# Front transfers, bias rows, deviations, raw-row logits and new orders in a fused two-layer block

## The chip, the cores and the metric

The kernel runs on all 8 cores of one Trainium2 chip, as one program with no exchange between the cores. The metric is the device time of the slowest core in microseconds. Each core writes 256 of the 2048 rows of the output.

## The reference, cut to what matters

x is 4 x 512 x 128, the context 4 x 32 x 128. Two layers follow each other, each an attention over the context (16 heads of 8) and a block of experts, each added to x behind a gate:

```python
x = x + tanh(g_xattn[0]) * attention0(layernorm(x), context)   # q, k, v, softmax, @ Wo.T + bo
x = x + tanh(g_ffn[0])   * experts0(layernorm(x))              # see below
x = x + tanh(g_xattn[1]) * attention1(layernorm(x), context)   # @ W_o + b_o
x = x + tanh(g_ffn[1])   * experts1(layernorm(x))              # 16 routed, top 4, and 2 shared
# experts0: logits = xf @ Wr + br; S = softmax(logits); each of 8 experts takes
# the 256 rows of all 2048 with its highest S, so every core needs the logits of all rows
# mid = silu(tokens @ W_up + b_up); out = mid @ W_down + b_down; y[idx] += gate * out
# layernorm: (x - mean) / sqrt(var + 1e-5)
```

## The kernel before, in words

Each core computes attention 0 and the router of layer 0 for all 2048 rows, in four batches b = 0 to 3 of four tiles of 128 rows, its own 256 rows first. All that follows (experts 0, attention 1, experts 1) it does for its own two tiles only.

A stage is written `NAME:a:b`. Each engine has its own list of stages (`ORDER`, L89), written out by hand, and works through it in that order; semaphores join the engines. The stages of one batch, with the engine that does the main work: `LS` statistics of the rows on VectorE (L1013, L1016) and their deviation `rstd` on POOL (L437, L438, a power of -0.5); `LA` the normalised rows `XN` on VectorE (L388); `LN` their turn on TensorE (L673) and the copy to `XT` on ScalarE (L537); `Q` queries (L699; `Q_hi` L546, `Q_lo` L1029); `SM` scores for the maximum, one tile at a time (L713, L714), reduced on VectorE (L1039), and after the fourth tile the maxima `nm` (L1047, L1048); `NT` their turn (L723, copy L1054); `ST` the scores in four chunks (L737 to L743) with exponentials on ScalarE (L559); `PV` values and sums (L761, L765) with the inverse sums on ScalarE (L570, L572); `WG` the product `AT` on VectorE (L1062); `O` the output projection (L776) and its sum into `X` on VectorE (L1074, L1076). `LS:0:b` and `LN:0:b` are of the first layer norm, `1:b` of the norm before the router, `2:0` and `3:0` of those of layer 1. `M0` turns a mask into rows of `shift` (L1171). `K` and `V` are keys and values (L679, L690; L1178, L1182), `KS` and `KP` split the keys and place them by head (L377), KS and batch 0 on VectorE, `KP:0:1` to `KP:0:3` on POOL.

The output bias is added ahead of time: POOL computes `XB = X + bias` (stage `XB`, L456), which VectorE adds to the projection. `OP` are POOL's preparations: OP:4 the gate times `wo` and the bias, OP:1 the gate times the second bias, OP:5 the issue of two DMAs for the expert weights, OP:0 the keys of layer 1, OP:3 and OP:2 the low parts `wup_lo` of the expert weights (L491, L484).

The router: `R0` logits (L784, then L1188 to L1192 on VectorE, exponential L611), `RP` probabilities, `TT` their turn into the table `TAB`, `CN` counts of own rows against rivals, `RK`, `RR`, `P1` ranks and first pivots, `C1` counts against these, `H1`, `P2`, `C2`, `H2`, `SE` the second round and the selection. `UP0` and `DN` are the products of experts 0, `BD` their sum. `KW` are idle products on zeros (L874), which compute nothing; each of these stages waits for a signal of its own (pivots, deviations and the like). `XL` splits the rows for the expert products; `R1`, `GA`, `TG`, `SG`, `UP1`, `DN1`, `FA` are experts 1.

A PSUM bank serves many stages in TensorE's order: `may_fill` waits until all uses before have been read, `is_full` and `is_read` are the other sides (`bank_uses` counts the uses). Bank `PQ` serves K, Q, O, R0, H1, H2, SE and R1.

All transfers but three go from SP's queue in the order EARLY (identity, keys), QUERY (query and value weights, biases on rows), the whole first mask, MASKING, X of batches 1 to 3, LATE, expert weights. X of batch 0 goes from ScalarE's queue, the two of OP:5 from POOL's.

Of the kernel before, what the change touches and what calls it, by code (L numbers as in the profile page):

```python
# [69 lines left out]
W_PARTS = [W_COLS[_n][0] for _n in ("ident", "wq0", "mask_rows", "wo0")] + [NW]  # L70
# [20 lines left out]
        K:0:0 KW:0:0 LN:0:0 Q:0:0 V:0:0 KW:1:0 SM:0:0 SM:1:0 LN:0:1 Q:0:1 SM:2:0 SM:3:0 V:1:0 NT:0:0 SM:0:1 ST:0:0 K:1:0  # L91
        SM:1:1 PV:0:0 SM:2:1 SM:3:1 LN:0:2 O:0:0 NT:0:1 Q:0:2 ST:0:1 LN:1:0 SM:0:2 SM:1:2 R0:0:0 PV:0:1 LN:0:3 SM:2:2
        UP0:0:0 UP0:1:0 TT:0:0 O:0:1 UP0:3:0 TU:0:0 UP0:2:0 SM:3:2 Q:0:3 UP0:4:0 NT:0:2 SM:0:3 ST:0:2 PV:0:2 RR:0:0
        UP0:5:0 LN:1:1 UP0:6:0 SM:1:3 O:0:2 UP0:7:0 SM:2:3 UP0:9:0 UP0:8:0 SM:3:3 R0:0:1 UP0:11:0 UP0:10:0 LN:1:2 NT:0:3
        ST:0:3 R0:0:2 PV:0:3 TT:0:1 DN:0:0 TT:0:2 O:0:3 DN:2:0 DN:4:0 DN:1:0 LN:1:3 R0:0:3 DN:3:0 DN:6:0 TT:0:3 DN:5:0
# [1406 lines left out]
```

## Time and profile before

| | |
|---|---|
| time, median of 3 runs | 159.26 us (158.64 to 161.29) |
| the profiled execution | 157.96 us |
| its span (slowest core, core 3) | 156.2 us |
| spans of the cores | 153.0 to 156.2 us |
| busy | TensorE 113.9 us, VectorE 103.6, ScalarE 54.7, POOL 37.0 |
| moved | 8.09 MB |

The span goes from the first to the last instruction of the slowest core; the execution's own time is 1.8 us longer. In the profile PE is TensorE's matmul, PEld its load of weights, DVE is VectorE, ACT ScalarE, POOL GpSimd, SP the engine that issues most DMAs. L12 is line 12 of the kernel before. An engine that waits isn't busy, but an instruction that has started and can't go on counts as busy.

### The profile page before, as it was taken

How to read it: one execution, taken by the hardware profiler on the slowest of the kernel's cores; microseconds unless marked ns; L12 is line 12 of the kernel's file. 1: busy time of each engine (PE TensorE's matmuls, PEld its weight loads, DVE VectorE, ACT ScalarE, POOL GpSimd, SP SyncE). 2: the span in 40 equal slices, each digit the busy share in tenths (PEclk: the TensorE clock that was granted, in tenths of full speed). 3: DMA queues.
4: the chain of work that ended last, by engine and by line, in shares of the span. 5: the costliest groups of instructions: out<-in, count | busy, mean ns of one | idle time of the engine just before them, and what ended most of it. 6: DMA issues, size and time to landing. Idle time of an engine off the chain costs nothing. (4 is left out here: it accounts for less than half of the span.)

```text
span 156.2 us, 1902 instructions; the slowest of 8 cores (153.0 to 156.2 us)
## 1 busy us (share of the span) xinstructions
PE 113.9 (73%) x586; PEld 71.8 (46%) x586; DVE 103.6 (66%) x318; ACT 54.7 (35%) x112; POOL 37.0 (24%) x52
## 2 busy tenths in 40 slices
PE   0607953049967999629998799998869489269993
PEld 0204721035444557316546566867627144147672
DVE  5159499999287778899999765657678150446342
ACT  3401111003351539398447674401144205025500
POOL 1130459996053400007800300030002100100000
PEclk9999999556996999975899999999999999955999
DMA  3999767980000000000000000000000000000001
GB/s 65 245 268 324 207 171 178 284 267 0 0 4 0 0 0 0 0 0 6 2 0 0 0 0 4 0 0 0 0 0 2 2 4 0 0 0 0 0 4 34
DMA packets 7481, 8.09 MB, mean 52 GB/s; under 512 B 454, under 2 KB 6670, under 8 KB 7439
## 3 DMA queue, kind: packets, MB, share of 16 engines
q1 hardware_dynamic: 6271, 6.41, 15.2%
q0 software_dynamic: 672, 1.29, 2.9%
q10 hardware_dynamic: 528, 0.26, 0.7%
q8 instruction: 5, 0.08, 0.2%
q14 instruction: 5, 0.04, 0.1%
HBM read 7.83 MB, written 0.13 MB: 51 GB/s over the span
## 5 line engine op out<-in xcount | busy, mean ns | idle before, releaser
L559 ACT ACTIVATE PT<-bank 128x512 f32<-128x512 f32 (+1 forms) x20 | 11.1, 555 | 24.5 <-PE bank L743 19.7
L437 POOL TENSOR_SCALAR vare<-mv 128x4 f32<-128x4 f32 (+1 forms) x10 | 2.5, 251 | 70.8 <-DVE mv L1016 70.8
L1039 DVE TENSOR_REDUCE mx<-bank 128x16 f32<-128x512 f32 x18 | 12.0, 682 | 8.0 <-PE bank L714 7.9
L388 DVE TENSOR_SCALAR XN<-X,mv,rstd 128x128 f32<-128x128 f32 x36 | 12.8, 419 | 4.9 <-issue 4.9
L537 ACT ACTIVATE XT<-bank 128x512 f32<-128x512 f32 (+1 forms) x10 | 5.5, 551 | 25.4 <-PE bank L673 25.4
L673 PE MATMUL bank<-W,XN 128*128 128x128 f32 x36 | 7.5, 319 | 8.8 <-DVE XN L388 8.6
L737 PE MATMUL bank<-Q_hi,K_hi 128*128 128x512 f32 (+1 forms) x20 | 13.3, 664 | 0.0
L723 PE MATMUL bank<-W,nm 128*32 128x128 bf16 x18 | 2.2, 254 | 13.3 <-DVE nm L1048 13.3
L874 PE MATMUL bank<-idle 128*128 128x512 bf16 x40 | 11.7, 436 | 0.0
L812 PE MATMUL bank<-wdn,MID 128*128 128x256 f32 (+1 forms) x48 | 11.2, 382 | 0.0
L673 PEld LDWEIGHTS bank<-W,XN 128*128 128x128 f32 x36 | 4.8, 147 | 13.1 <-issue 6.4
L438 POOL TENSOR_TENSOR rstd<-vare,minus_half 128x4 f32<-128x4 f32 (+1 forms) x10 | 9.7, 974 | 0.8
L1013 DVE BATCH_NORM_STATS2 stats<-X 128x6 f32<-128x128 f32 x36 | 7.9, 279 | 2.9 <-DMA X<-in_x 2.7
L456 POOL TENSOR_TENSOR XB<-X,W 128x512 f32<-128x512 f32 (+1 forms) x5 | 5.7, 1164 | 16.4 <-DVE X L1085 16.4
L713 PE MATMUL bank<-K_hi,Q_hi 128*128 128x512 f32 x18 | 9.2, 540 | 0.6 <-ACT Q_hi L546 0.6
L699 PE MATMUL bank<-XT,W 128*128 128x512 f32 (+1 forms) x10 | 6.9, 784 | 3.3 <-DVE Q_lo L1029 1.9
L812 PEld LDWEIGHTS bank<-wdn,MID 128*128 128x128 f32 (+1 forms) x48 | 8.7, 190 | 1.0
L738 PE MATMUL bank<-Q_hi,K_lo 128*128 128x512 f32 (+1 forms) x20 | 8.7, 433 | 0.0
L739 PE MATMUL bank<-Q_lo,K_hi 128*128 128x512 f32 (+1 forms) x20 | 8.6, 428 | 0.0
L723 PEld LDWEIGHTS bank<-W,nm 128*32 128x32 bf16 x18 | 1.3, 108 | 14.4 <-issue 13.3
L1048 DVE SCALAR_TENSOR_TENSOR nm<-mx,nm 128x64 bf16<-128x64 f32 (+1 forms) x5 | 7.4, 1490 | 0.2
L714 PE MATMUL bank<-W,shift 128*128 128x512 bf16 x18 | 7.5, 419 | 0.0
(189 smaller groups left out, 263.3 us busy)
## 6 DMA issues: line engine op xcount, KB each, us to landing
wdn<-in_w_down SPq DMA_DIRECT2D x2, 512.0 KB
W<-in_weights SPq DMA_DIRECT2D x1, 975.5 KB, 14.2
X<-in_x SPq DMA_DIRECT2D x3, 256.0 KB, 10.7
TAB<-in_w_up SPq DMA_DIRECT2D x1, 682.0 KB, 9.0
wup_hi<-in_w_up POOLq DMA_DIRECT2D x1, 682.0 KB, 8.3
wup<-in_w_up SPq DMA_DIRECT2D x1, 576.0 KB, 7.0
wdn<-in_w_dn SPq DMA_DIRECT2D x1, 576.0 KB, 8.2
wup_hi<-in_w_up POOLq DMA_DIRECT2D x1, 576.0 KB, 8.7
```

The source lines that it names most:

```text
L388: eng.tensor_scalar(XN[:, n % DEPTH, j, :], X[:, t, :], mv[:, t, 0:1], rstd[:, t:t + 1], ALU.subtract, ALU.mult).then_inc(xn_done[n], 1)
L438: pool.tensor_tensor(rstd[:, t], vare[:, t], minus_half[:, 0:ln_tiles(a)], ALU.pow)\
L559: act.activation(PT[:, n % 2, c, 0:s], bank[k][:, 0:s], ACT.Exp).then_inc(read_out[k], 1)
L673: ins = pe.transpose(bank[TP][:, 128 * j:128 * j + 128], XN[:, n % DEPTH, j, :], ident)
L713: pe.matmul(bank[k][:], Q_hi[:, n % DEPTH, t], K_hi[:, at, :], start=True, stop=False)
L737: pe.matmul(o, K_hi[:, at, r], Q_hi[:, n % DEPTH, 0:s], start=True, stop=False)
L738: pe.matmul(o, K_lo[:, at, r], Q_hi[:, n % DEPTH, 0:s], start=False, stop=False)
L739: pe.matmul(o, K_hi[:, at, r], Q_lo[:, n % DEPTH, 0:s], start=False, stop=False)
L812: ins = pe.matmul(bank[k][:, 2 * D * (g % 2):2 * D * (g % 2) + 2 * D], MID[0:rows_in, NF * g + f, 128 * j:128 * j + 128], wdn[0:rows_in, f ...
L874: pe.matmul(bank[k][:], idle[:, 0:128], idle[:], start=True, stop=True)
L1013: ins = dve.bn_stats(stats[:, t0 + j, :], X[:, t0 + j, :])
L1039: dve.tensor_reduce(mx[:, t0 + j, :], bank[k][:].rearrange("p (h k) -> p h k", h=H), AX_X, ALU.max)\
```

## The change

Seven things are changed together.

1. *Front transfers.* The weights are laid out anew: `wq0` is in EARLY, the bias of the first values stands beside their weights, and `rows` (the output biases, the router's bias, the other value bias) is at the head of LATE. X of batches 0 and 1 both go from ScalarE's queue. From SP's queue go EARLY, the mask of batch 0 alone, the 32 partitions of `mask_rows` that aren't zero (VectorE clears the others), the values' part, MASKING, the masks of the other batches, X of batches 2 and 3, LATE.
2. *Bias as row products.* `XB` is gone. POOL splits both biases once into three bf16 rows (`split_biases`, in place of OP:1), and TensorE begins every `O` with a product of `one_rows` and these rows over all columns of the bank; the projections add to it. VectorE adds the bank to `X` itself.
3. *Deviations on ScalarE.* `LS:0:0`, `LS:0:1`, `LS:1:3` and `LS:2:0` stand in ScalarE's list: a logarithm and an exponential. The six others stay on POOL.
4. *Router logits from raw rows.* For batches 1 to 3 of the second norm there is no `LA`: TensorE turns `X` itself, multiplies with router weights whose columns are centred once (`WR`), and VectorE multiplies the logits by `rstd` before it adds the bias.
5. *Idle products* wait only for their bank, and stand at other places: 34 in all, 40 before.
6. *Semaphores* for the parts of the transfers.
7. *Orders.* All four lists are new.

```diff
-W_PARTS = [W_COLS[_n][0] for _n in ("ident", "wq0", "mask_rows", "wo0")] + [NW]
+W_PARTS = [W_COLS[_n][0] for _n in ("ident", "wv0", "shift_rows", "rows")] + [NW]
...
+        K:0:0 V:0:0 KW:4:3 LN:0:0 Q:0:0 KW:8:17 SM:0:0 LN:0:1 Q:0:1 SM:1:0 SM:2:0 SM:3:0 V:1:0 SM:0:1 SM:1:1 NT:0:0
+        SM:2:1 ST:0:0 SM:3:1 K:1:0 PV:0:0 NT:0:1 LN:0:2 O:0:0 Q:0:2 ST:0:1 LN:1:0 WR:0:0 SM:0:2 SM:1:2 R0:0:0 LN:0:3
+        PV:0:1 UP0:0:0 KW:2:63 SM:2:2 TT:0:0 O:0:1 UP0:1:0 TU:0:0 UP0:3:0 KW:4:77 Q:0:3 UP0:2:0 SM:3:2 SM:0:3 UP0:4:0
+        NT:0:2 ST:0:2 SM:1:3 UP0:6:0 PV:0:2 UP0:5:0 SM:2:3 RR:0:0 SM:3:3 LN:1:1 O:0:2 UP0:8:0 UP0:7:0 LN:1:2 UP0:10:0
+        UP0:9:0 R0:0:1 UP0:11:0 NT:0:3 R0:0:2 ST:0:3 TT:0:1 PV:0:3 DN:0:0 TT:0:2 O:0:3 DN:1:0 LN:1:3 DN:4:0 R0:0:3
+        DN:2:0 DN:5:0 TT:0:3 DN:6:0 H1:0:0 DN:3:0 DN:7:0 H2:0:0 SE:0:0 BD:1:0 KW:3:32 KW:6:23 LN:2:0 Q:1:0 SM:4:0 SM:5:0
+        KW:3:45 NT:1:0 ST:1:0 PV:1:0 O:1:0 LN:3:0 R1:0:0 KW:4:55 UP1:0:0 TG:0:0 UP1:1:0 SG:1:0 SG:0:0 UP1:2:0 SG:3:0
...
+        K:0:0 LS:0:0 LN:0:0 LS:0:1 Q:0:0 LN:0:1 Q:0:1 ST:0:0 PV:0:0 K:1:0 LN:0:2 Q:0:2 ST:0:1 WR:0:0 LN:1:0 LN:0:3
...
+        UP0:11:0 R0:0:1 ST:0:3 R0:0:2 TT:0:1 PV:0:3 TT:0:2 LN:1:3 LS:1:3 R0:0:3 TT:0:3 C2:0:0 BD:1:0 LS:2:0 LN:2:0 Q:1:0
...
+        LS:0:0 LS:0:1 LA:0:0 M0:0:0 KS:0:0 V:0:0 LA:0:1 LS:0:2 Q:0:0 M0:0:1 SM:0:0 LS:0:3 SM:1:0 SM:2:0 Q:0:1 SM:3:0
+        SM:0:1 SM:1:1 NT:0:0 SM:2:1 M0:0:2 V:1:0 SM:3:1 LA:0:2 NT:0:1 WG:0:0 O:0:0 LS:1:0 Q:0:2 LA:1:0 LA:0:3 M0:0:3
+        SM:0:2 SM:1:2 R0:0:0 XL:1:0 RP:0:0 WG:0:1 SM:2:2 O:0:1 TU:0:0 SM:3:2 CN:7:0 NT:0:2 LS:1:1 CN:13:0 CN:0:0 CN:8:0
+        CN:4:0 CN:11:0 SM:0:3 Q:0:3 CN:1:0 SM:1:3 RK:0:0 WG:0:2 P1:0:0 SM:2:3 O:0:2 LS:1:2 SM:3:3 R0:0:1 NT:0:3 RP:0:1
+        C1:0:0 R0:0:2 RP:0:2 WG:0:3 O:0:3 C1:1:0 LS:1:3 C1:2:0 R0:0:3 RP:0:3 C1:3:0 P2:0:0 C2:0:0 SE:0:0 M1:0:0 BD:0:0
...
+        LS:0:2 KP:0:1 OP:4:0 OP:1:0 OP:5:0 KP:0:2 KP:0:3 LS:0:3 OP:0:0 OP:3:0 LS:1:0 LS:1:1 OP:2:0 LS:1:2 LS:3:0""",
...
             weights_part(EARLY)
-            weights_part(QUERY)
-            sp.dma_start(mask0[64:96, :], mask_t0).then_inc(mask_in[0], 16)
+            sp.dma_start(mask0[64:96, 0:S], mask_t0[:, 0:S]).then_inc(first_mask_in, 16)
+            sp.dma_start(W[64:96, first_mask], weights[64:96, first_mask]).then_inc(mask_rows_in, 16)
+            sp.dma_start(W[:, values_part], weights[:, values_part]).then_inc(w_in[QUERY], 16)
             weights_part(MASKING)
-            for b in range(1, B):
+            sp.dma_start(mask0[64:96, S:B * S], mask_t0[:, S:B * S]).then_inc(mask_in[0], 16)
+            for b in range(2, B):
...
+            def split_biases():
+                pool.wait_ge(pool_const, WO)
+                both = rows[:, 0:2 * D]
+                parts = bias_rows[:].rearrange("p a h -> p (a h)")
+                link(pool.tensor_copy(parts[0:96, :], both[0:96, :]))
+                link(pool.tensor_tensor(bias_rest[0:96, :], both[0:96, :], parts[0:96, :], ALU.subtract))
+                link(pool.tensor_copy(parts[32:64, :], bias_rest[32:64, :]))
+                link(pool.tensor_copy(parts[64:96, :], bias_rest[64:96, :]))
+                link(pool.tensor_tensor(bias_rest[64:96, :], bias_rest[64:96, :], parts[64:96, :], ALU.subtract))
+                pool.tensor_copy(parts[64:96, :], bias_rest[64:96, :]).then_inc(bias_rows_done, 1)
...
+            def rstd_of(a, b):          # on ScalarE
+                t = slice(TB * b, TB * b + ln_tiles(a))
+                tables("natural_log_exp_and_others")
+                act.wait_ge(var_done[(a, b)], 1)
+                act.activation(vare[:, t], mv[:, t, 1], ACT.Ln, bias=eps[:, 0:1]).then_inc(log_done, 1)
+                act.wait_ge(log_done, logs[0])
+                act.activation(rstd[:, t], vare[:, t], ACT.Exp, scale=-0.5).then_inc(rstd_done[(a, b)], 1)
...
+            def turn_attended(b):
+                may_fill(pe, TP, "LN", 1, b)
+                is_read(pe, PQ, "O", 0, b)
+                for j in range(TB):
+                    ins = pe.transpose(bank[TP][:, 128 * j:128 * j + 128], X[:, TB * b + j, :], ident)
...
+            def centre_router():
+                may_fill(pe, PQ, "WR")
+                fill(PQ)(pe.matmul(bank[PQ][:, 0:E0], centre[:], w("wr0"), start=True, stop=True))
...
+                pe.matmul(bank[PQ][:, 0:D * tiles].rearrange("p (t h) -> p t h", t=tiles), one_rows[:],
+                          spread(bias_rows[:, layer, :], 1, tiles), start=True, stop=False)
...
-                dve.wait_ge(xb_done, n + 1)
-                    ins = dve.tensor_tensor(x_of, bank[PQ][:, 0:D * tiles], xb_of, ALU.add)
+                    ins = dve.tensor_tensor(x_of, bank[PQ][:, 0:D * tiles], x_of, ALU.add)
...
+                    dve.wait_ge(rstd_done[(1, b)], 1)
+                    dve.tensor_tensor(LG[:, t, :], raw, spread(rstd[:, t], 2, E0), ALU.mult).then_inc(read_out[PQ], 1)
+                    link(dve.tensor_tensor(LG[:, t, :], LG[:, t, :], bias, ALU.add))
```

## Rows read from the trace of the kernel before

**Rows 1.** The page: tenths in 40 slices of TensorE, granted clock, data moved.

```profile
PE   0607953049967999629998799998869489269993
...
PEclk9999999556996999975899999999999999955999
...
GB/s 65 245 268 324 207 171 178 284 267 0 0 4 0 0 0 0 0 0 6 2 0 0 0 0 4 0 0 0 0 0 2 2 4 0 0 0 0 0 4 34
```

**Rows 2.** The list of waits: engine, line, releaser, total us, times, longest.

```profile
PE bank L723 <- DVE nm L1048: 13.3, 5, 8.5
```

**Rows 3.** Windows: us; busy of PE, PEld, DVE, ACT, POOL; clock, DMA share, GB/s.

```profile
24.80:33.30 8.50, 0.00 (x0) 0.01 (x1) 8.36 (x7) 0.00 (x0) 8.48 (x11) 0.67 0.99 270
...
62.00:72.00 10.00, 5.77 (x27) 3.62 (x26) 9.00 (x33) 7.28 (x24) 0.90 (x2) 0.83 0.00 1
...
72.00:84.00 12.00, 11.24 (x57) 6.35 (x55) 11.30 (x31) 7.22 (x11) 5.61 (x6) 0.86 0.01 2
...
84.00:100.00 16.00, 14.80 (x95) 10.03 (x94) 10.79 (x42) 9.63 (x18) 1.26 (x2) 1.00 0.00 1
```

**Rows 4.** L1048's five instructions, then the timeline (start, us, engine) of 27 to 36.

```profile
L1048 DVE SCALAR_TENSOR_TENSOR nm<-mx,nm x5: 192/226/5806, 27.4 to 127.1; 128x64 bf16<-128x64 f32 x4, 128x32 bf16<-128x32 f32 x1
...
27.02 0.57 POOL L463 DMA_DIRECT2D wup_hi<-in_w_up  x1
...
27.37 5.81 DVE L1048 SCALAR_TENSOR_TENSOR nm<-mx,nm 128x64 bf16<-128x64 f32 x1
...
29.61 2.47 POOL L456 TENSOR_TENSOR XB<-X,W 128x512 f32<-128x512 f32 x2
...
32.05 1.03 POOL L377 TENSOR_TENSOR K_hi<-W,kcol_hi 128x512 fp32r<-128x512 f32 x1
...
34.48 3.10 POOL L491 TENSOR_TENSOR wup_lo<-TAB,wup_hi 128x1364 fp32r<-128x1364 f32 x1 [0.39 <-DMA wup_hi<-in_w_up]
...
34.50 3.92 DVE L388 TENSOR_SCALAR XN<-X,mv,rstd 128x128 f32<-128x128 f32 x4
...
34.52 0.98 PE L737 MATMUL bank<-Q_hi,K_hi 128*128 128x512 f32 x1
```

**Rows 5.** The timeline of VectorE from 8 to 27 us.

```profile
8.08 0.87 DVE L1013 BATCH_NORM_STATS2 stats<-X 128x6 f32<-128x128 f32 x4 [2.72 <-DMA X<-in_x]
...
8.98 0.38 DVE L1016 BATCH_NORM_AGGREGATE mv<-stats 128x2 f32<-128x6 f32 x4
...
10.93 0.42 DVE L1171 TENSOR_SCALAR shift<-HG 32x512 bf16<-32x512 int32 x1 [1.57 <-DMA HG<-in_mask_t]
...
11.38 1.11 DVE L388 TENSOR_SCALAR XN<-X,mv,rstd 128x128 f32<-128x128 f32 x4
...
17.58 0.69 DVE L1178 TENSOR_TENSOR VB<-bank,W 128x512 f32<-128x512 f32 x1 [2.09 <-PE bank L690]
...
26.77 0.56 DVE L1047 TENSOR_SCALAR nm<-mx 128x64 bf16<-128x64 f32 x1
```

**Rows 6.** The timeline of VectorE at the router's last batch.

```profile
100.26 0.69 DVE L1074 TENSOR_TENSOR X<-bank,XB 128x512 f32<-128x512 f32 x1 [1.01 <-PE bank L776]
...
107.22 0.19 DVE L1188 TENSOR_TENSOR LG<-bank,W 128x32 f32<-128x32 f32 x1 [0.46 <-PE bank L784]
```

**Rows 7.** DMA issues: engine, KB each, median us from issue to landing.

```profile
X<-in_x ACTq DMA_DIRECT2D x1, 256.0 KB, 7.3
```

**Rows 8.** The timeline of TensorE: six idle products at the full clock.

```profile
113.86 1.46 PE L874 MATMUL bank<-idle 128*128 128x512 bf16 x6
```

**Rows 9.** The timeline of TensorE: the first product of ST:0:1.

```profile
49.24 1.42 PE L737 MATMUL bank<-Q_hi,K_hi 128*128 128x512 f32 x1
```

**Rows 10.** The timeline of VectorE in the ranking.

```profile
75.08 1.32 DVE L1261 TENSOR_TENSOR rank<-rank,near 128x16 f32<-128x16 f32 x1
...
76.44 1.45 DVE L1262 TENSOR_TENSOR RX<-rank,W 128x256 bf16<-128x256 f32 x1
```

**Rows 11.** The timeline of POOL ahead of attention 1.

```profile
121.11 0.71 POOL L438 TENSOR_TENSOR rstd<-vare,minus_half 128x2 f32<-128x2 f32 x1
```

More of the change, by code:

```diff
@@ L90 @@
     "tensor": """
[L91 to L95, printed above, removed]
@@ L137, in use @@
     def use(k, *key):
-        uses[k][key] = len(uses[k])
+        uses[k][key] = len([other for other in uses[k] if other[0] != "KW"])
     for name, a, b in stages:
-        if name == "LN":
+        if name == "KW":
+            uses[b % 10][(name, a, b)] = len([key for key in uses[b % 10] if key[0] != name])
+        elif name == "LN":
             use(TP, name, a, b)
@@ L315, in build @@
         bo_g = [rows[:, D * layer:D * layer + D] for layer in range(2)]
-        bv = [rows[:, 2 * D + E0 + D * layer:3 * D + E0 + D * layer] for layer in range(2)]
+        bv = [w("bv0"), rows[:, 2 * D + E0:3 * D + E0]]
         x_dram = x.rearrange("(t p) h -> p t h", p=128)
@@ L360, in build @@
         IDLE, HALF, BK, WO = range(1, 5)
-        BO1, UP1_LO = range(1, 3)
+        UP1_LO = 1
         def keys_at(layer, b):
@@ L475, in operands @@
                 elif part == 1:
[L477 to L479 removed]
+                    split_biases()
                 elif part == 2:
@@ L495, in _ @@
             pool.memset(idle[:].bitcast(I32), 0).then_inc(pool_const, 1)
+            pool.memset(bias_rows[:].bitcast(I32), 0)
+            link(pool.memset(one_rows[:].bitcast(I32), 0))
+            for part in range(3):
+                link(pool.memset(one_rows[32 * part:32 * part + 1, :], 1.0))
             pool.memset(no_key[:], NO_KEY_SUM)
+            pool.memset(eps[:], LN_EPS)
             pool.memset(minus_half[:], -0.5).then_inc(pool_const, 1)
@@ L513, in _ @@
         def _(act):
-            act.dma_start(X[:, 0:TB, :], x_dram[:, 0:TB, :]).then_inc(x_in[0], 16)
+            for b in range(2):
+                t = slice(TB * b, TB * b + TB)
+                act.dma_start(X[:, t, :], x_dram[:, t, :]).then_inc(x_in[b], 16)
             act.preload_act_table_set("exp_and_others")
@@ L857, in select, with idle_products @@
                 fill(PQ)(ins)
[L860 to L872 removed]
+            def idle_products(products, place):
+                k = place % 10
+                pe.wait_ge(pool_const, IDLE)
+                may_fill(pe, k, "KW", products, place)
                 for _ in range(products):
@@ L941, in _ @@
                     values(a)
+                elif name == "LN" and a == 1 and b > 0:
+                    turn_attended(b)
                 elif name == "LN":
                     turn(a, b)
+                elif name == "WR":
+                    centre_router()
                 elif name == "Q":
```

130 lines of the change are left out of this document (62 added, 68 removed).

## The prediction

> **What bounds the kernel now.** I read the table of tenths first: TensorE is busy in most slices and yet has one hole, in which it does nothing at all, with slices of a granted clock of 0.5 and 0.6 behind it [rows 1]. The chain of waits that ended last holds only the last expert stage and does not reach back to that hole, so I went on with the list of waits, where the longest wait of TensorE is 8.5 us, for `nm` of L1048 [rows 2]. The windows show the same stretch, 24.8 to 33.3: TensorE 0.00 us of work, VectorE 8.36 of 8.5, POOL 8.48 of 8.5 [rows 3]. The timeline says what VectorE did: one instruction on 128x64 elements that lasts 5.81 us, where the median of its five is 226 ns. It starts while POOL issues its second DMA, and it ends only when POOL, working without a gap through two `K_hi`/`K_lo` pairs and two `XB` sums, is at the end of the fifth of these instructions [rows 4]. A little later `XN` needs 3.92 us for four tiles (1.11 is what they take elsewhere [rows 5]) while POOL computes `wup_lo` for 3.10 us [rows 4]. So the front is bound by VectorE being held by POOL, not by work.
>
> Before the hole: VectorE waits for the mask to land (10.93), though the deviations of batch 0 were ready, and later 2.09 us for the value products, which TensorE does after the queries [rows 5]. Later TensorE is busy 11.2 of 12 and 14.8 of 16 us; only 62 to 72 leaves it 4.2 us idle [rows 3]. From 100 us on a chain through the router's last batch sets the time [rows 6].
>
> **The change, part by part, on the profiled execution** (157.96 us, span 156.2; the median of the runs is 159.26, so 1.3 is added at the end).
>
> *Front transfers and the first order.* X of batches 0 and 1 now go from ScalarE's queue, the first batch's mask and the mask rows ahead of the values. The mask is no longer the last to land. But LS:0:1 now stands ahead of LA:0:0 on VectorE (and its deviation ahead of Q on ScalarE), so the second batch's X is. It is 256 KB right behind the first, which was used at 8.08; at the 268 to 324 GB/s of slices 3 and 4 [rows 1] that is 1 us alone and about 2 beside SP's transfers, so landing about 10 and normalising at about 11.4: nothing gained, nothing lost. Ends: landing with X0 (starts 10.6), or as late as three quarters of another 7.3 us after it [rows 7] (13.5, then 2 us lost). From there to `nm` took 15.39 us before (11.38 to 26.77), 2.09 of it the wait for the values. V is now ahead of LN on TensorE, so the wait goes; LS:0:1 (0.87 + 0.38) lies before, the mask (0.42) behind: 15.4 - 2.1 - 1.25 + 0.42 = 12.5, `nm` at 23.9, 2.9 earlier [rows 5]. The idle products KW:8 between Q and SM:0:0 take 8 x 0.24 = 1.9 us (six take 1.46 [rows 8]) and VectorE has its statistics in that time: nothing. LATE is 196 KB larger and what lies ahead of it, X1 included, some 290 KB smaller; V:1:0, which needs it, waited for nothing before: nothing.
>
> *The held instruction.* POOL loses both `XB` sums and gets `split_biases`, seven instructions of 0.3 to 0.7 us with a semaphore between each. `nm` meets these; gaps let VectorE in. I allow 0.5 us. TensorE turns the maxima at about 25 and ST:0:0 starts at about 26, against 34.52 before [rows 4]. POOL then issues its two DMAs (about 27.5) and runs KP:0:2 and KP:0:3, 4.2 us without a gap. So I let the hold happen again, 5.8 us, to the product `VB` of V:1:0 from about 28. TensorE has ST:0:0 (16 products of 512 columns at 0.24, 3.9 us [rows 8]) and, an estimate, 3 us of SM:3:1, K:1 and PV:0:0 meanwhile, so only NT:0:1, LN:0:2 and O:0:0 are late. Next POOL runs OP:0 and `wup_lo`, which hold `XN` about 2 us. ST:0:1 then starts at about 41.5; before it was 49.24 [rows 9]. **Gain 7.7.** Ends: no hold at all, 4 more; a second long hold in this stretch, 5 less. I take the middle since the rows show a hold each time POOL runs on.
> What the row shows is a hold over five POOL instructions. The Trainium skill (SBUF — State Buffer, "Who interferes with whom") says that the shared port pair is locked for the whole instruction and the other engine blocks. By that rule alone `nm` would have been free after one POOL instruction. The sum would be 4 us lower with it; it has its place among the rivals.
>
> *XB, deviations, raw rows, in the middle.* VectorE loses LA:1:1, 1:2, 1:3, 3 x 1.11 = 3.3 us, and the two instructions that the other `XB` pair held, 1.32 and 1.45 us [rows 10] for what are 0.2 and 0.4 us of work: 2.2. It gains three additions of 0.22. Net 4.8 us of VectorE, but TensorE is nearly full in most of that stretch. I count what falls into 62 to 72, **1.5**; ends 0 and 4.
> The row products: one bf16 product of 512 columns per batch, 0.24 us at the full clock [rows 8], and 0.48 at the lower one; it stands in the wait for `AT`'s reader, ahead of four products, so it is on the path. Four of them, with the centred router (one small product, one ScalarE copy, one more turn of bank PQ): **-1.2**; ends -0.6 and -2.5. Transposes of X cost what those of XN did.
>
> *The router's last batch.* Before: the sum at 100.26, then statistics, POOL's power, `XN`, turn and products, logits read at 107.22 [rows 6]. After: TensorE turns X as soon as it is written (101, behind one DN part), the copy and the products follow, done at 104.4. VectorE does C1:1 (0.8), LS (1.25), C1:2 (1.2) after the sum, so it is free at 104.2; Ln and Exp on ScalarE end before that. Logits at 104.4, plus the extra multiply 0.2. **Gain 2.6**; cover: both sides end together, so up to 0.5 of it may go. DN:3 and DN:7 between H1 and H2 are hidden by the pivot search.
>
> *The tail.* LS:2:0 on ScalarE: two short activations in place of 0.71 us of power and the sum before it on POOL [rows 11]: 0.4 gained; O:1:0 has 256 more columns, 0.1 lost; LS:3:0 stays on POOL. Nine idle products ahead of LN:2:0 end about when `XN` is there. One group of four is gone ahead of O:1:0: the clock in 134 to 144 may fall a little sooner, ends -1 and +1. **Gain 0.3.**
>
> Sum: 7.7 + 1.5 - 1.2 + 2.6 + 0.3 = 10.9. 157.96 - 10.9 = 147.1; with the 1.3, 148.4 in the median, said as **148.5**.
>
> **Rivals.**
> *No long hold.* POOL's order breaks its runs, or each hold lasts one instruction. Against it: the traces of all cores show the same long hold at the same place of POOL's list. It gives 148.5 - 4 = 144.5. Chance 0.15. The skill's rule named above would bring this one.
> *The hold falls on the path, or X1 is late.* A second hold of 5 us where TensorE has nothing, or 2 us of X1 with 3 of hold: 153.5. For it: NT:0:1, LA:0:2 and WG:0:0 all stand behind V:1:0 on VectorE. Chance 0.20.
> *TensorE takes over.* It is at 14.8 of 16 us from 84 to 100, and bias products, idle products and the centred router all go there; the terms 1.5 and half of 2.6 vanish, and the row products cost 2.5: 152.6. Chance 0.09.
> *The change doesn't do what it says.* The first maxima come no earlier because X1 and the held VectorE move together, and the router's gain is covered by the C1 counts: 157 to 161. Chance 0.07.
> *Slower.* POOL's order puts OP:1, OP:5, KP:0:2 and KP:0:3 in one row. If VectorE is held through `split_biases` too, the hold starts at `nm` itself (24) and lasts until POOL's run ends at 33.5, and OP:0 with OP:3 (6.2 us) hold it again before NT:0:1. TensorE would then idle 9.5 and 6 us, the low clock comes back twice at some 2 us each. Against the 8.5 + 3 lost before, that is 8 us more, less the 4.3 of the other terms: 163. It decides from about 15 us of TensorE idle between 24 and 45. Against it: the semaphore gaps. Chance 0.04.
>
> **How the numbers follow.** Forecast, 146 to 151.5: 0.45. A measurement of this kernel tells about 2% from no change, here 156.1 to 162.4. Of the cases, 0.45 + 0.15 + 0.20 + 0.09 less a little at the upper edge are faster by more: 0.85; within 2% 0.10; slower 0.05. The range from 143.5 to 155.5 takes in the first four cases but for their ends, and leaves out some 0.2.
>
> **What would show it.** In the profile after: statistics of batch 1 before the first `XN`, this at 11 to 12 us; L1048's successor short at 24 to 25; the TensorE hole of two slices gone and no clock of 0.5 behind it; one VectorE instruction of some 5 us at `VB` at 28 to 34; ST:0:1 at 41 to 42; the ranking's VectorE instructions short; the router's last logits 3 us nearer to the last sum. Wrong is it if TensorE idles over 4 us in one piece before 45 us, if X1 lands after 12, or if slices past 60 us are no shorter than before.

## The result

The changed kernel takes 141.81 us in the median of four runs (141.30 to 143.28), against 158.95 of the kernel before on the same chip (157.27 to 161.29): a ratio of 0.897, interval 0.885 to 0.908, or 17 us. Here and below medians are over all executions, while ratios and intervals leave out those in which the cores of a die ran longer at a lower clock. Forecast were 148.5, with a range of 143.5 to 155.5. It is 6.7 us faster than forecast and lies below the range. The profiled span is 141.1 (core 1; the others 135.5 to 140.1), 15.1 shorter than before.

The table of tenths of the kernel after. In before [rows 1] TensorE had an empty slice between slices of 3 and 4 tenths, and the clock stood at 5, 5 and 6 there and behind it:

```profile
PE   0207787797598997799999999979497693199992
...
PEclk9999999999999999968999999999959999856999
...
GB/s 41 230 221 322 286 282 112 285 142 279 0 0 0 0 0 5 2 0 0 2 0 5 0 0 0 0 0 0 0 5 2 0 0 0 0 0 0 5 0 37
```

The hole is gone. The clock still falls in the middle (6 and 8, from 60 us on), at the sum of the gated experts (5, from 102 us on, new) and near the end (8, 5 and 6, from 120 us on). In the list of waits (engine, line, releaser, total us, times, longest) nothing is left of the 8.5 us for `nm` [rows 2]:

```profile
PE bank L723 <- DMA W<-in_weights: 5.7, 1, 5.7
...
PE bank L717 <- DVE XN L398: 3.8, 3, 3.0
```

The first of these is the wait for the first weights.

The start of each step in the two profiles, and what each stretch gave back:

| first instruction of | before | after | earlier | stretch |
|---|---|---|---|---|
| `XN` of batch 0 | 11.38 | 12.06 | -0.7 | |
| `nm`, first | 26.77 | 25.74 | 1.0 | |
| NT:0:0 on TensorE | 33.32 | 26.63 | 6.7 | |
| ST:0:1 | 49.24 | 39.20 | 10.0 | front 10.0 |
| ST:0:2 | 71.08 | 60.72 | 10.4 | |
| ST:0:3 | 90.01 | 77.23 | 12.8 | middle 2.8 |
| sum of O:0:3 | 100.26 | 87.44 | 12.8 | |
| logits of batch 3 | 107.22 | 91.33 | 15.9 | router 3.1 |
| `X` behind the gated sum | 119.55 | 105.16 | 14.4 | -1.5 |
| end of the span | 156.2 | 141.1 | 15.1 | tail 0.7 |

These are the slowest core of each profile. The medians of all eight cores give for the same stretches 9.9, 3.4, 3.1, -1.3 and 0.5.

The timeline of the front, all engines (start, us, engine, line, operation, in brackets the idle time before it). `nm` is L1094 and L1095 now, TensorE's turn of it L768:

```profile
9.69 0.87 DVE L1060 BATCH_NORM_STATS2 stats<-X 128x6 f32<-128x128 f32 x4 [3.61 <-DMA X<-in_x]
...
11.61 2.05 PE L734 MATMUL bank<-W,ctx 128*128 128x128 f32 x8 [5.14 <-DMA W<-in_weights]
...
12.06 1.08 DVE L398 TENSOR_SCALAR XN<-X,mv,rstd 128x128 f32<-128x128 f32 x4
...
13.45 1.91 PE L915 MATMUL bank<-idle 128*128 128x512 bf16 x4
15.15 1.06 PE L717 MATMUL bank<-W,XN 128*128 128x128 f32 x4
...
17.93 1.89 PE L915 MATMUL bank<-idle 128*128 128x512 bf16 x8
...
26.09 0.44 DVE L1095 SCALAR_TENSOR_TENSOR nm<-mx,nm 128x64 bf16<-128x64 f32 x1
...
27.63 0.59 PE L782 MATMUL bank<-Q_hi,K_hi 128*128 128x512 f32 x1
...
28.98 0.56 POOL L472 DMA_DIRECT2D wup_hi<-in_w_up  x1
...
29.55 0.29 DVE L1227 TENSOR_TENSOR VB<-VB,W 128x128 f32<-128x128 f32 x1
...
29.61 1.14 POOL L387 TENSOR_TENSOR K_hi<-W,kcol_hi 128x512 fp32r<-128x512 f32 x1
...
34.00 1.11 DVE L398 TENSOR_SCALAR XN<-X,mv,rstd 128x128 f32<-128x128 f32 x4
...
38.93 3.16 POOL L498 TENSOR_TENSOR wup_lo<-TAB,wup_hi 128x1364 fp32r<-128x1364 f32 x1
39.20 0.79 PE L782 MATMUL bank<-Q_hi,K_hi 128*128 128x512 f32 x1
```

L1095 takes 0.44 us where its like in [rows 4] took 5.81. POOL still issues its DMAs and still runs four placements without a gap behind them, but `VB` (L1227) comes at the end of the last issue (28.98 + 0.56 = 29.54), takes 0.29, and nothing waits. So it is on seven of the eight cores; on core 2 `VB` comes later, and no instruction is held there either. The second hold is gone too: `XN` of batch 2 took 3.92 us beside `wup_lo` [rows 4] and takes 1.11 now at 34.00, since `wup_lo` runs only from 38.93 on.

The weights of the values landed only at 11.6, so TensorE, with V:0:0 ahead, turned the first rows at 15.15 although `XN` was being written from 12.06 on and complete at 13.14.

The router's last batch and the gated sum after:

```profile
87.44 0.69 DVE L1119 TENSOR_TENSOR X<-bank,X 128x512 f32<-128x512 f32 x1 [1.41 <-PE bank L825]
...
91.33 0.19 DVE L1241 TENSOR_TENSOR LG<-bank,rstd 128x32 f32<-128x32 f32 x1 [0.19 <-PE bank L833]
...
101.62 3.50 PE L925 MATMUL bank<-GO,W 128*128 128x128 f32 x16 [0.76 <-ACT GO L603]
```

From the sum to the logits are 3.9 us, 7.0 before [rows 6]. The 16 products of the gated sum take 3.50; in the kernel before they took 2.20. There the six idle products of [rows 8] stood between DN:7:0 and H2:0:0, ahead of this sum; the new order has none at this place. In the same execution core 4 did the 16 products in 2.21 us, and on it the stretch from the logits to `X` took 12.5 us, against 13.8 on core 1 and 12.3 before.

### The profile page after: what moved, and what is told of

Read it like the earlier page. It is cut to its first block and busy times, and to the rows that moved or that the text cites. A ratio compares the mean times of both kernels' runs of the same rounds, so it can differ in the third digit from the quotient of the medians.

```text
span 141.1 us, 1898 instructions; the slowest of 8 cores (135.5 to 141.1 us)
## 1 busy us (share of the span) xinstructions
PE 109.0 (77%) x587; PEld 71.2 (50%) x587; DVE 89.0 (63%) x309; ACT 57.1 (40%) x123; POOL 30.3 (21%) x51
## 5 line engine op out<-in xcount | busy, mean ns | idle before, releaser
L572 ACT ACTIVATE PT<-bank 128x512 f32<-128x512 f32 (+1 forms) x20 | 11.1, 555 | 16.2 <-PE bank L788 11.4
L550 ACT ACTIVATE XT<-bank 128x512 f32<-128x512 f32 (+1 forms) x10 | 5.5, 553 | 17.7 <-PE bank L717 14.8
L782 PE MATMUL bank<-Q_hi,K_hi 128*128 128x512 f32 (+1 forms) x20 | 11.1, 554 | 0.2
L915 PE MATMUL bank<-idle 128*128 128x512 bf16 x34 | 10.4, 444 | 0.0
L398 DVE TENSOR_SCALAR XN<-X,mv,rstd 128x128 f32<-128x128 f32 x24 | 6.7, 340 | 4.6 <-POOL rstd L452 2.1
L717 PE MATMUL bank<-W,XN 128*128 128x128 f32 x24 | 5.1, 326 | 4.7 <-DVE XN L398 3.8
L1109 DVE TENSOR_TENSOR AT<-bank,AT 128x512 f32<-128x512 f32 (+1 forms) x5 | 3.2, 636 | 7.3 <-ACT AT L585 7.3
L743 PE MATMUL bank<-XT,W 128*128 128x512 f32 (+1 forms) x10 | 5.0, 582 | 2.9 <-ACT XT L550 2.1
L717 PEld LDWEIGHTS bank<-W,XN 128*128 128x128 f32 x24 | 3.5, 162 | 6.7 <-issue 5.1
L788 PE MATMUL bank<-shift,W 128*128 128x512 bf16 x16 | 6.8, 422 | 0.0
L734 PE MATMUL bank<-W,ctx 128*128 128x128 f32 x10 | 2.4, 405 | 5.1 <-DMA W<-in_weights 5.1
L452 POOL TENSOR_TENSOR rstd<-vare,minus_half 128x4 f32<-128x4 f32 (+1 forms) x6 | 5.9, 991 | 0.5
```

The source lines that it names most:

```text
L572: act.activation(PT[:, n % 2, c, 0:s], bank[k][:, 0:s], ACT.Exp).then_inc(read_out[k], 1)
L717: ins = pe.transpose(bank[TP][:, 128 * j:128 * j + 128], XN[:, n % DEPTH, j, :], ident)
L782: pe.matmul(o, K_hi[:, at, r], Q_hi[:, n % DEPTH, 0:s], start=True, stop=False)
L788: fill(k)(pe.matmul(o, w16("shift_rows")[:, r], shift[0][:, b, :], start=False, stop=True))
L915: pe.matmul(bank[k][:], idle[:, 0:128], idle[:], start=True, stop=True)
```

## Experiments: the held instruction

Theory H: VectorE is held for a whole run of POOL instructions, if it asks while POOL issues a DMA and POOL goes on behind it without a gap. Rivals: D, writing the DMA's descriptors holds it for some 5.5 us whatever follows; R, any unbroken POOL run holds it, with or without the DMA.

**The DMA issue behind the run** (kernel before):

```diff
-OP:4:0 OP:5:0 KP:0:3 XB:0:0 XB:0:1 KP:0:2 OP:3:0
+OP:4:0 KP:0:3 XB:0:0 XB:0:1 KP:0:2 OP:5:0 OP:3:0
```

> The kernel before with one edit in POOL's list: the issue of its two DMAs (OP:5) stands behind KP:0:2 and not ahead of KP:0:3. Theory H (the long hold of VectorE needs both: a request for the shared port while POOL issues a DMA, and a run of POOL instructions without a gap behind it): the maxima instruction L1048 meets only single POOL instructions and takes at most 1.3 us, TensorE's hole of 8.5 us shrinks to some 4, the time falls by 4 to 6 us. Rival D (writing the DMA's descriptors holds the port for some 5.5 us, whatever follows): L1048 is short as well, but another VectorE instruction is held about 5 us behind the issue at about 33. Rival R (any POOL run without a gap holds VectorE to its end, DMA or not): L1048 still takes over 5 us, since K_hi, K_lo, XB, XB, K_hi, K_lo start even earlier, and the time stays within 1 us.

153.0 us, ratio 0.957 (0.947 to 0.968). The timeline of VectorE and POOL; L1048 now starts within POOL's first pair:

```profile
26.45 1.05 POOL L377 TENSOR_TENSOR K_lo<-W,kcol 128x512 fp32r<-128x512 f32 x1
...
26.58 1.00 DVE L1048 SCALAR_TENSOR_TENSOR nm<-mx,nm 128x64 bf16<-128x64 f32 x1
...
27.82 1.05 DVE L1182 TENSOR_TENSOR VB<-VB,W 128x128 f32<-128x128 f32 x1
```

The same run of POOL instructions, and VectorE gets in behind single ones: 1.00 and 1.05 us in place of 5.81, the same within 0.01 us on all eight cores. R falls. H wants this. D had also wanted another instruction held for 5 us behind the issue; none is, but the only VectorE instruction that starts in the second issue there is a short one with a single input (`shift`, 0.42 us), so D isn't settled here.

**Gaps in the run** (kernel before): POOL sets a cell and waits for its own last instruction behind every placement and sum.

```diff
+                if gap:
+                    gap(eng.memset(gap_cell[:], 0.0))
...
+                link(pool.memset(gap_cell[:], 0.0))
```

> The kernel before, with a small memset and a wait for it on POOL behind each pair of placed keys and behind each XB, so that POOL's run behind the DMA issue has gaps. Theory H and rival R: L1048 is held only to the first gap, about 2.3 us instead of 5.8, and the time falls by about 3 us. Rival D: L1048 still takes 5.8 us and the time stays within 1 us.

153.2 us, ratio 0.967 (0.956 to 0.978).

```profile
24.25 0.88 DVE L1051 TENSOR_SCALAR nm<-mx 128x64 bf16<-128x64 f32 x1
24.82 0.57 POOL L467 DMA_DIRECT2D wup_hi<-in_w_up  x1
...
25.16 0.23 DVE L1052 SCALAR_TENSOR_TENSOR nm<-mx,nm 128x64 bf16<-128x64 f32 x1
...
25.40 1.06 POOL L378 TENSOR_TENSOR K_hi<-W,kcol_hi 128x512 fp32r<-128x512 f32 x1
...
25.62 1.00 DVE L1186 TENSOR_TENSOR VB<-VB,W 128x128 f32<-128x128 f32 x1
```

The instruction (L1052 here) starts 0.34 us after the start of the second issue, as in [rows 4] (0.35), and isn't held at all, on any of the eight cores. D falls: the same DMA, the same moment, 0.23 us. But H, too, had expected otherwise: it let the instruction wait for the first gap, some 2.3 us. It was over at 25.39, as the first placement began (25.40), and the first gap lies behind that placement. So the run shows that the hold goes with this edit, and not by which way. One thing differs ahead of it: L1051 starts 0.43 us into the first issue (24.25 against 23.82), where L1047 started 0.74 us into it (26.77 against 26.03). That the gaps as such let VectorE in isn't shown.

**A shorter run** (kernel before, the `XB` stages taken out of POOL's list and the output biases left out of the computation):

```diff
-                dve.wait_ge(xb_done, n + 1)
-                xb_of = XB[:, n % 2, 0:tiles, :].rearrange("p t h -> p (t h)")
+                xb_of = x_of
```

> The kernel before without the XB sums on POOL and the waits for them; the output biases of both attentions are left out of the result. POOL's run behind the DMA issue is two instructions (2.5 us) shorter. Theory H and rival R: L1048 takes about 3.3 us, and the two held instructions of the ranking become short as well, so the time falls by 4 to 5 us. Rival D: L1048 still takes 5.8 us, the time falls by 1 to 2 us.

156.2 us, ratio 0.989 (0.979 to 0.999).

```profile
27.23 3.38 DVE L1048 SCALAR_TENSOR_TENSOR nm<-mx,nm 128x64 bf16<-128x64 f32 x1
...
30.48 1.03 POOL L377 TENSOR_TENSOR K_lo<-W,kcol 128x512 fp32r<-128x512 f32 x1
...
72.37 0.17 DVE L1260 TENSOR_TENSOR rank<-rank,near 128x16 f32<-128x16 f32 x1
...
72.58 0.42 DVE L1261 TENSOR_TENSOR RX<-rank,W 128x256 bf16<-128x256 f32 x1
```

With two instructions taken out of the run the hold is 3.38 us, on all eight cores: it grows with the run and ends as the last instruction of it begins (27.23 + 3.38 = 30.61, begun 30.48). D had wanted 5.8 here, so it falls by this run as well. The two instructions of the ranking became short as expected (1.32 and 1.45 in [rows 10]), but the time fell by 2 us only, not by 4 to 5.

**The hold provoked in the new kernel**: the splitting of the biases moved behind the DMAs and the placements, so that VectorE asks in the issue.

```diff
-OP:4:0 OP:1:0 OP:5:0 KP:0:2 KP:0:3 LS:0:3
+OP:4:0 OP:5:0 KP:0:2 KP:0:3 OP:1:0 LS:0:3
```

> The changed kernel with OP:5, KP:0:2 and KP:0:3 ahead of the splitting of the biases on POOL, so that the first maxima instruction again meets the issue of the second DMA with four key placings (4.2 us) behind it. Theory H: this instruction is held until the third or fourth of them ends, 3 to 4.3 us, TensorE gets a hole of some 4 us, the time rises by 3 to 4 us over the changed kernel (ratio to before 0.915 to 0.925). Rival D: it is held 5.8 us, ratio 0.93. If nothing is held, the ratio stays 0.897.

148.5 us, ratio 0.939 (0.931 to 0.947).

```profile
24.76 0.56 POOL L472 DMA_DIRECT2D wup_hi<-in_w_up  x1
...
25.20 3.25 DVE L1094 TENSOR_SCALAR nm<-mx 128x64 bf16<-128x64 f32 x1
...
28.35 1.03 POOL L387 TENSOR_TENSOR K_lo<-W,kcol 128x512 fp32r<-128x512 f32 x1
...
28.48 0.99 DVE L1095 SCALAR_TENSOR_TENSOR nm<-mx,nm 128x64 bf16<-128x64 f32 x1
...
31.66 0.63 PE L783 MATMUL bank<-Q_hi,K_lo 128*128 128x512 f32 x1
...
44.72 0.80 PE L782 MATMUL bank<-Q_hi,K_hi 128*128 128x512 f32 x1
...
PEclk9999999956999999995999869999999999956999
```

One entry moved in POOL's list brings the hold back, 3.25 us and 0.99 behind it, with a clock of 5 and 6. Two cores of this execution, 0 and 5, show the other case: there `nm` isn't ready in the issue and starts over 1.6 us behind its end, beside the same placements, and it takes 1.48 and 1.50 us. On core 0:

```profile
24.35 1.48 DVE L1094 TENSOR_SCALAR nm<-mx 128x64 bf16<-128x64 f32 x1
```

On the other six it takes 3.24 or 3.25. ST:0:1 starts at 44.7 instead of 39.2. Of these 5.5 us the turn of `nm` is 2.9 later, and from there on 2.6 more are lost up to the end of ST:0:0, whose first products take 0.63 us instead of 0.40 at the lower clock. They are not made up: the kernel takes some 6.7 more than the changed one, where 3 to 4 were expected. A hold with the fall of the clock behind it costs about as much as my forecast missed, though here it falls on `nm`, and there I had put it on `VB`.

## Experiments: the other parts

The changed kernel, deviations on POOL, late logits from normalized rows and no row product were measured together on one chip, the rest on another.

> The changed kernel as it is, once more, as the yardstick for the three partial versions beside it. Both theories (that the held instruction is gone for good; that it was absent once by chance) speak of the same rows: before it nm of V:0:0 ends near 26, and the VectorE instruction on VB near 29.5 us takes 0.29 us. Theory H, not held: its VectorE instructions near the last front DMA issue stay under 1.1 us, time 141 to 143. Rival, chance: in another execution an instruction of 3 to 6 us appears between 25 and 34 us and the span is 3 to 6 us longer.

142.5 us, ratio 0.8955 (0.890 to 0.901). On core 0 X is used from 7.77 on, and `nm`, ST:0:1 and everything behind it come 1.5 us earlier than on core 1 of the first profile: that much the landing of X moves from one core and execution to the next. `VB` again takes 0.29 us just ahead of POOL's run, on all eight cores, and in the four partial versions below it takes 0.29 or 0.7. In none of these versions does a VectorE instruction of any core reach 1.5 us. The absence of the hold was not chance in this order.

**Deviations on POOL**:

```diff
-        K:0:0 LS:0:0 LN:0:0 LS:0:1 Q:0:0 LN:0:1
+        K:0:0 LN:0:0 Q:0:0 LN:0:1
...
-        LS:0:2 KP:0:1 OP:4:0 OP:1:0
+        LS:0:0 LS:0:1 LS:0:2 KP:0:1 OP:4:0 OP:1:0
```

LS:1:3 and LS:2:0 go back in the same way.

> The changed kernel with all reciprocal square roots of the layer norms back on GpSimd instead of ScalarE. Theory: the deviations' place was worth little, because in the trace of the new kernel ScalarE is waited for as much as GpSimd: +0.5 to +1.5 us, at the first batches (GpSimd has the XN waits of some 0.5 us each) and at LN:2:0 and LN:1:3. Rival: this part carries the gain of the middle that I had not summed (the 1.3 us above my 1.5): +3 us or more, with the distance from ST:0:1 to ST:0:3 longer by 1.5 us or more.

143.3 us, ratio 0.8995 (0.894 to 0.905). That is 0.7 us more, but the intervals overlap: not told apart from nothing, and surely not 3. In the medians of the eight cores the logits of batch 3 come 4.25 us after the sum instead of 3.89.

**Late logits from normalized rows**:

```diff
-SM:0:3 Q:0:3 CN:1:0 SM:1:3 RK:0:0 WG:0:2 P1:0:0 SM:2:3 O:0:2 LS:1:2 SM:3:3 R0:0:1
+SM:0:3 Q:0:3 CN:1:0 SM:1:3 RK:0:0 LA:1:1 WG:0:2 P1:0:0 SM:2:3 O:0:2 LS:1:2 SM:3:3 LA:1:2 R0:0:1
...
-                    route_logits(b, ("R0", b), wr0_centred[:] if b > 0 else w("wr0"), E0, 1)
+                    route_logits(b, ("R0", b), w("wr0"), E0, 1)
```

LA:1:3 comes back in the same way, `WR` goes, and TensorE turns `XN` again.

> The changed kernel with the router's logits of batches 1 to 3 taken from the normalized rows again (VectorE makes the extra row LA:1:b, no products with raw rows). Theory: this undoes the router's gain of its last batch: +2.5 to +3.5 us, all of it between the last sum of X of O:0:3 and the logits LG of batch 3 (3.9 us in the new kernel, near 7 here), nothing before. Rival: the extra VectorE work also stretches the middle, +4 to +5 us, with ST:0:3 already later by over 1 us.

155.2 us, ratio 0.982 (0.971 to 0.992): 12.7 us more than the kernel beside it, four times what I expected, and not at the place I expected alone. TensorE's timeline, and the windows (us; busy of PE, PEld, DVE, ACT, POOL; granted clock):

```profile
74.67 1.00 PE L717 MATMUL bank<-W,XN 128*128 128x128 f32 x4 [3.41 <-DVE XN L398]
...
97.84 1.15 PE L717 MATMUL bank<-W,XN 128*128 128x128 f32 x4 [2.96 <-DVE XN L398]
...
72.00:84.00 12.00, 9.33 (x42) 7.26 (x42) 6.65 (x30) 3.90 (x7) 1.26 (x2) 0.68 0.00 0
...
100.00:110.00 10.00, 10.00 (x38) 8.36 (x37) 3.84 (x16) 0.83 (x2) 0.00 (x0) 0.64 0.00 0
```

The same windows of the changed kernel:

```profile
72.00:84.00 12.00, 11.99 (x81) 8.33 (x80) 9.38 (x40) 8.36 (x18) 1.26 (x2) 1.00 0.00 1
...
100.00:110.00 10.00, 7.26 (x33) 4.99 (x32) 4.96 (x19) 3.53 (x12) 0.00 (x0) 0.83 0.01 2
```

The new order turns the rows of batch 2 two upward products behind the sum that writes them. Raw rows are ready there; normalized ones need statistics, POOL and VectorE first, so TensorE stands still for 3.41 us, and 2.96 at batch 3. With the stalls and behind them it is granted 0.68 and 0.64 in these windows, where the changed kernel has 1.00 and 0.83. The fall of the first window is on every core (0.50 to 0.75), that of the second on this slowest core alone: the other seven have 1.00 there.

**The same, with the turns eased** behind ready work:

```diff
-UP0:8:0 UP0:7:0 LN:1:2 UP0:10:0 UP0:9:0 R0:0:1 UP0:11:0 NT:0:3 R0:0:2 ST:0:3
+UP0:8:0 UP0:7:0 UP0:10:0 UP0:9:0 R0:0:1 UP0:11:0 LN:1:2 NT:0:3 ST:0:3 R0:0:2
...
-O:0:3 DN:1:0 LN:1:3 DN:4:0 R0:0:3 DN:2:0 DN:5:0
+O:0:3 DN:1:0 DN:4:0 DN:2:0 LN:1:3 R0:0:3 DN:5:0
```

> The previous version with normalized rows for the late logits (155.2 us), but with the two turns that TensorE waited for moved behind work that was ready, about as in the kernel before: LN:1:2 behind the last upward product, LN:1:3 behind two more downward products. Theory W (what cost 12.7 us was that TensorE stood still 3.4 and 3.0 us for XN in the new order, and that it then ran at a granted clock of 0.6 to 0.7 for some 20 us): the waits fall to about 1 us each, the clock stays at 1.00 in the stretch 72 to 90 us, and the time is 147 to 150. Rival, the extra VectorE and GpSimd work of normalizing is itself what costs: 153 to 156 wherever the turns stand.

150.9 us, ratio 0.954 (0.946 to 0.963), above the 147 to 150 of the theory and below the 153 to 156 of the rival.

```profile
74.35 1.00 PE L717 MATMUL bank<-W,XN 128*128 128x128 f32 x4 [1.01 <-DVE XN L398]
...
94.12 1.01 PE L717 MATMUL bank<-W,XN 128*128 128x128 f32 x4 [0.37 <-DVE XN L398]
...
72.00:84.00 12.00, 10.31 (x47) 6.98 (x46) 5.71 (x25) 5.62 (x10) 1.26 (x2) 0.72 0.01 1
```

The waits shrink to 1.01 and 0.37 as expected, and 4.3 us come back; the clock falls all the same, to 0.72 on this core and 0.86 on the other seven, where it was expected to stay. Stretch by stretch, on the slowest core, with the median of the eight cores in brackets:

| us | before | after | normalized rows | the same, eased |
|---|---|---|---|---|
| ST:0:2 to ST:0:3 | 18.9 (18.8) | 16.5 (15.4) | 21.1 (21.3) | 18.4 (17.2) |
| ST:0:3 to the sum of O:0:3 | 10.2 (10.2) | 10.2 (10.2) | 12.9 (12.7) | 13.3 (12.0) |
| sum to the logits of batch 3 | 7.0 (7.0) | 3.9 (3.9) | 9.5 (7.4) | 7.1 (7.1) |
| logits to `X` behind the gated sum | 12.3 (12.3) | 13.8 (13.6) | 13.7 (12.5) | 14.8 (14.2) |

The first two stretches are to be read together, since R0:0:2, some 0.9 us of products, stands behind ST:0:3 in the kernel before and in the eased one, and ahead of it in the two others. In the medians they sum to 29.1, 25.6, 34.0 and 29.3. So eased, with normalized rows, the kernel is back where it was before in these two, and in the third within 0.2 us: the 3.4 and 3.1 that the change gained there in the medians come from the raw rows with the order that they allow. Part of it is the clock: in ST:0:3 one to three products of each kind take 0.63 us in the eased kernel instead of 0.40. How much of the 3.4 is the clock and how much the wait, and why the clock also falls behind the short wait, these runs don't settle.

**No row product** (the output bias left out of the computation):

```diff
-                pe.matmul(bank[PQ][:, 0:D * tiles].rearrange("p (t h) -> p t h", t=tiles), one_rows[:],
-                          spread(bias_rows[:, layer, :], 1, tiles), start=True, stop=False)
```

> The changed kernel without the output bias's row product on TensorE; the output bias is left out of the computation altogether. This prices the row products by themselves. Theory: eight products of 0.38 us, of which those that stand ahead of a critical attention output cost their time: -0.5 to -1.2 us. Rival: they lie in TensorE's waits for VectorE, -0.3 us or nothing. A third: with a shorter busy stretch the clock of TensorE moves and the time changes by over 1.5 us either way, to be seen in the granted clock by slices.

142.2 us, ratio 0.895 (0.890 to 0.900), 0.3 less than the kernel beside it, within the intervals: the rival, the products lie in waits.

**Two attempts to beat it.** Six idle products between DN:7:0 and H2:0:0:

```diff
-DN:3:0 DN:7:0 H2:0:0
+DN:3:0 DN:7:0 KW:6:14 H2:0:0
```

> The changed kernel with six more idle products on TensorE between DN:7:0 and H2:0:0, ahead of the sum of the gated experts, whose 16 products took 3.50 us in the new kernel at the lower clock and 2.20 in the kernel before. Theory: the granted clock had fallen because TensorE stood still at 98.5 to 101 us, and with the hole filled the sum takes 2.2 again: -1.3 us, less up to 0.5 if H2 starts later. Rival: the clock falls all the same and the products push H2 back: +0.5 to +1 us.

142.4 us, ratio 0.897 (0.890 to 0.905).

```profile
100.40 1.46 PE L915 MATMUL bank<-idle 128*128 128x512 bf16 x6
...
101.70 0.17 PE L896 MATMUL bank<-chosen,W 128*128 128x1 bf16 x1
...
103.42 2.21 PE L925 MATMUL bank<-GO,W 128*128 128x128 f32 x16 [0.76 <-ACT GO L603]
```

The six products are back where the kernel before had them, and the sum takes 2.21 us, on all eight cores, as the theory says. But H2 starts 0.7 us later against H1 than before the edit (4.0 for 3.3), and the time doesn't move.

The values behind the first turn:

```diff
-K:0:0 V:0:0 KW:4:3 LN:0:0 Q:0:0 KW:8:17 SM:0:0 LN:0:1 Q:0:1
+K:0:0 KW:4:3 LN:0:0 Q:0:0 KW:4:17 SM:0:0 LN:0:1 V:0:0 Q:0:1
...
-K:0:0 LS:0:0 LN:0:0 LS:0:1 Q:0:0
+K:0:0 LS:0:0 LS:0:1 LN:0:0 Q:0:0
...
-LS:0:0 LS:0:1 LA:0:0 M0:0:0 KS:0:0 V:0:0 LA:0:1 LS:0:2 Q:0:0 M0:0:1 SM:0:0 LS:0:3 SM:1:0 SM:2:0
+LS:0:0 LS:0:1 LA:0:0 M0:0:0 KS:0:0 LA:0:1 LS:0:2 Q:0:0 M0:0:1 SM:0:0 LS:0:3 SM:1:0 V:0:0 SM:2:0
```

The last pair is VectorE's list: its two sums for the values move between the maxima. Four of the eight idle products ahead of SM:0:0 are gone as well.

> The changed kernel with its front order changed: the values' product V:0:0 no longer stands ahead of the first turned rows on TensorE (their weights land last, 11.6 us, while the first XN is ready from 12.1 and waits until 15.2), ScalarE takes the second deviation ahead of the first copy. Theory: V:0:0 ahead of LN:0:0 is why nm came only 1.0 us earlier than before where I had predicted 2.9; without it nm comes 1.5 to 2 us earlier and the whole kernel follows: -1.5 to -2 us. Rival 1: the first XN is late for other reasons and nothing moves, within 0.5 us. Rival 2: with everything earlier a VectorE instruction falls into the DMA issue of GpSimd ahead of its unbroken run (25 to 28 us) and is held 3 us: +1 to +2 us.

143.4 us, ratio 0.902 (0.892 to 0.911).

```profile
11.73 1.24 PE L717 MATMUL bank<-W,XN 128*128 128x128 f32 x4 [3.68 <-DVE XN L398]
...
13.75 2.04 PE L743 MATMUL bank<-XT,W 128*128 128x512 f32 x2 [0.78 <-ACT XT L550]
...
25.84 0.20 DVE L1094 TENSOR_SCALAR nm<-mx 128x64 bf16<-128x64 f32 x1
```

The rows are turned 3.4 us earlier and `nm` is where it was (25.84 against 25.74). The query products (L743) take 2.04 us for two, where they take 1.10 in the changed kernel: there TensorE had done the values and four idle products first, in one piece. From the first `XN` to `nm` the eight cores take 14.0 us in the median, 13.7 in the changed kernel. `nm` itself comes at 24.1 and 24.2. My theory's gain isn't there, but that the order costs nothing isn't shown: the edit also put VectorE's two sums for the values, 1.5 us from 22.38 on, right ahead of the last maxima, which a version with them in their old place would have to tell apart.

Both edits together:

> The last two edits together. If both theories hold they add up: 138.5 to 139.5 us against some 142 of the changed kernel. If one edit moves the clock's fall to another place, the sum is less than the parts, to be seen in the granted clock by slices.

144.4 us, ratio 0.907 (0.895 to 0.919): no gain from either, so none from both.

## Why the prediction was wrong, step by step

- *X1 and the first `XN`* (forecast 11.4, landing about 10): statistics of batch 1 ran at 10.89 with no wait, `XN` at 12.06. The step held within its ends, 0.7 late. X of batch 0 itself was used 1.6 later than before on this core (9.69 for 8.08).
- *`nm` at 23.9, 2.9 earlier*: it came at 25.74, 1.0 earlier. I had taken the wait for the values out of the sum, but it had only moved: TensorE waits for their weights until 11.6 and then does them ahead of the first rows. One core tells little here, as `nm` differs by over 3 us between the cores of one profile; the medians of the eight cores are 25.5 before and 24.2 after, so 1.3 earlier. What a better order would give stays open, as the version above changed more than TensorE's order.
- *"So I let the hold happen again, 5.8 us"*: **this is the step that failed.** I took the hold to come wherever POOL runs on. In the runs a hold over several instructions came only where VectorE asked 0.34 to 0.45 us into POOL's second DMA issue with a run close behind it. In the new list `split_biases` stands between the gates and the DMAs and shifts their issue from 26.0 to 28.0, behind `nm`, and `VB` came as it ended. The 2 us of a second hold of `XN`, beside `wup_lo`, did not come either: it took 1.11. From the start of ST:0:0 to that of ST:0:1 I had forecast 15.5 us (26 to 41.5); measured were 11.6 (27.63 to 39.20), 3.9 less. The start was 1.6 late, so the term of 7.7 became 10.0. It was my first rival: no long hold, 144.5, chance 0.15, still 2.7 above the time. The size was wrong as well: I put 5.8 us behind a run of two placed pairs, 4.2 us long, and the provoked hold on the same run was 3.25.
- That rival spoke of *holds of one instruction*. The Trainium skill (SBUF — State Buffer, "Who interferes with whom") has the port pair locked for the whole instruction. The rows with no DMA issue ahead agree with it (1.00 us beside an instruction of 1.05). The rows of 5.81, 3.38 and 3.25 us do not: there VectorE was kept out over five, three and three of them.
- *Middle 1.5, row products -1.2*: together 0.3, measured 2.8. The row products cost about nothing (0.3 within the noise). The raw rows were mis-sized: I priced VectorE's saved instructions, and not that TensorE can turn the rows at once and so keeps working. By the medians this is worth 3.4 us, the lower clock behind a wait included.
- *The router's last batch 2.6*: 3.1. Right in place and nearly in size.
- *Tail 0.3*: 0.7 behind the gated sum, but 1.5 lost ahead of it, 1.3 of them because the clock is low in its 16 products. I had looked for the clock only behind `O:1:0`, and not at the group of six idle products that the new order takes away ahead of this sum.
- Two figures of the working are off and bear on nothing: `split_biases` has six instructions, not seven, and the other terms that the rival *Slower* takes off sum to 3.2, not 4.3, so it would be 164.

The stretches sum to 10.0 + 2.8 + 3.1 - 1.5 + 0.7 = 15.1, against 10.9. The remaining 2 us between 15.1 and the 17 of the medians are not in one place: the two profiled executions are only 14.7 apart, the one before (157.96) being below the median of its kernel and the one after (143.28) the longest of its four. The undone parts do not sum to the whole either (6.7 for the hold, 12.7 or 8.4 for the raw rows): each also brings a fall of the clock that the whole doesn't have.

## What to carry to other kernels

Where VectorE is held for microseconds, look at what POOL does at its start: a POOL DMA issue followed at once by a run of its instructions is worth an entry moved in the list. Here that alone took the time of the kernel before from 158.3 to 153.0. Price the removal of a dependency by the wait it takes from the bounding engine in the new order, stall and lower clock behind it included, and not by the instructions it saves on the other. A part that looks late may be serving as work that keeps TensorE going.

## What the runs showed of the hardware

- A VectorE instruction of 0.2 us took 5.81, 3.38 and 3.25 us when it started 0.34 to 0.45 us into POOL's second DMA issue with an unbroken run behind it, released as the last instruction of the run began. Without the issue ahead it took 1.00. Where it was over before the run began it wasn't held: 0.23 us in the version with gaps, started at 0.34, and 0.29 us for `VB` on cores 0 and 6 of the eased version, started at 0.01 and read from their timelines. What decides between the two isn't settled.
- The recorded clock and the rate can differ at the start: the slices show 9 in the front, and yet four idle products took 1.91 us at 13.45 and eight took 1.89 at 17.93 in the changed kernel. The first is 0.48 us each, the second 0.24, the full-clock duration of [rows 8].
